# Scores in paired planes: the transposed scores of a windowed attention get one operand of high and low halves, with mask and maximum in the rows below

## The chip, the cores and the metric

One core of a Trainium2 chip. The metric is device time in microseconds for one execution, the median over runs. TensorE (PE in the profile; PEld is its weight load), VectorE (DVE), ScalarE (ACT) and GpSimd (POOL) each run their own program in order and meet at semaphores; SyncE (SP) issues the DMAs. SBUF and PSUM have 128 partitions, called rows here; PSUM's banks hold 512 float32 columns each.

## The reference, cut to what matters

The input is four images of 256 channels and 64 x 64 pixels, float32. Each is normalised in groups, then goes through a block whose three branches are windowed attentions with dilation r = 1, 2, 3: every pixel attends to its 3 x 3 neighbours at distance r, in 8 heads of 32 channels. What the branches give is mixed by a 1x1 convolution, and a convolutional MLP follows.

```python
def _atrous_attn(q, k, v, num_heads, r):
    ...
    qh = q.reshape(B, num_heads, hd, H, W)
    kp = _unfold3(k, r).reshape(B, num_heads, hd, 9, H, W)
    attn = jax.nn.softmax(jnp.einsum('bnchw,bnckhw->bnkhw', qh, kp) * scale, axis=2)
    vp = _unfold3(v, r).reshape(B, num_heads, hd, 9, H, W)
    out = jnp.einsum('bnkhw,bnckhw->bnchw', attn, vp)
...
n1 = _ln(tx, ln1_w, ln1_b)
t1 = tx + _window_attn(n1, qkv1_w, proj1_w, proj1_b, NUM_HEADS, 1)
t2 = tx + _window_attn(n1, qkv2_w, proj2_w, proj2_b, NUM_HEADS, 2)
t3 = tx + _window_attn(n1, qkv3_w, proj3_w, proj3_b, NUM_HEADS, 3)
```

## The kernel before

A loop over the four images runs a front stage (group and layer norm, first convolutions), the attention of the three dilations, a second layer norm and the MLP.

**Blocks.** Attention works on blocks of 8 x 8 queries against the 10 x 10 keys around them, on the dilated lattice. A strip is eight queries high and 8 (r = 1, 2) or 9 (r = 3) blocks wide; `make_strips` gives 25 strips and NB = 209 blocks an image. The 100 x 64 scores of a head contain all pairs; a mask of large negative numbers takes away those that aren't neighbours. Two heads lie side by side in 128 columns, a pair; there are 4 pairs.

**Two halves.** To keep float32 precision, queries, keys, values and weights are stored as two float16 numbers, high and low, and a product is the sum of three (high x high, high x low, low x high).

**One block on TensorE** (`attention`, L832), in iteration n: `scores` of block n (the mask as a product of 400 columns, L761, and four products of high halves, L764); if a strip ended, two projections (tasks "p", L813); `weigh` of block n - 4 (L795); `turn_out` of n - 5, a transpose (L803); `scores_t` of n - 2, the scores again but with keys in rows: six products of 256 columns (L781: two groups of 128 channels, three half combinations each) and four that add the mask and take away the maximum (L785, with constants and the copied maximum in `left_b` and `right_b`); `turn_max` of n - 1, which transposes the row maxima (L772); then the tasks of the block.

**The other engines.** VectorE finds the maximum over the high scores (`take_max`, L1126), copies the transposed maxima into `right_b` (`copy_max`, L1131), and divides by the softmax sum (`normalise`). ScalarE takes the exponentials of `scores_t` twice, once to float16 and once to float32 (L1323, L1324), and copies the output out of PSUM (L1335). GpSimd subtracts them, which gives the low halves of the weights (`low_weights`, L627), and gathers the keys of a block five blocks ahead (`gather`, L619; 6 buffers). Of exponentials and weights there are two buffers. SP fetches the values of a block (L502).

**Tasks.** Queries, keys and values are made by TensorE from the normalised image, a group of rows at a time, into two PSUM banks in turn ("q" and "k", L828, and "v", L819). ScalarE writes the high half (`high_part`), VectorE the low half (`low_part`), then the bank is free. `make_tasks` puts the first queries, all keys and all values of r = 1 ahead of the loop (`BEFORE`, 34 tasks) and spreads the others over the blocks: a strip's slots 1 and 2 make the queries of the next strip, slots 0, 3, 5, 6 values, slots 5 to 7 keys; slot 5 has the projections too. SP writes values to DRAM (L474), from where L502 reads them, and copies queries to the layout of the products (`queries_apart`, L489, 8 DMAs a task), since each head's queries stand in its own 32 rows with zeros elsewhere. SP takes these in the order of the blocks.

Of the kernel before, what the change touches and what calls it, by code (L numbers as in the profile page):

```python
# [112 lines left out]
def make_tasks():  # L113
# [9 lines left out]
    for st in STRIPS:  # L123
        if st.index + 1 < len(STRIPS):
            slots[st.index][1] = [Task("q", STRIPS[st.index + 1].r, st.index + 1, 0)]
            slots[st.index][2] = [Task("q", STRIPS[st.index + 1].r, st.index + 1, 1)]
    for r in (2, 3):
# [7 lines left out]
        for st in old + by_r[r]:  # L135
            free = [i for i in (5, 6, 7, 3, 0) if i not in slots[st.index]]
# [45 lines left out]


# [27 lines left out]
for _n, _w in (("ident", P), ("cdiag", P), ("coff", P), ("mean", P), ("group", P), ("pairI", P), ("mask", 4 * NK),  # L211
               ("left", 4 * NK), ("right", P), ("spread", 4 * P)):
    CO[_n] = (_at, _at + _w)
    _at += _w
# [3 lines left out]
def build(nc, x, wqkv, wproj, wtrans, wconv, wpool, wc1, wc2, wdw, vecs, hvecs, consts, out):  # L218
    with ExitStack() as ctx:
# [24 lines left out]
        pair_b = sb("pair_b", [P, P], BF16)  # L244
        mask_b = sb("mask_b", [P, 4 * NK], BF16)
        left_b = sb("left_b", [96, 4, NK], BF16)
        right_b = sb("right_b", [96, 2, P], BF16)
# [8 lines left out]
        keys = sb("keys", [P, 2, CT, KH_, KW_], F16)  # L256

        room = sb("room", [P, 2 * 2 * CT * NBMAX * 4 * NQ // 2])
        work = sb("work", [P, NV * VROW + 2 * 2 * VROW + 2 * 512 + 2 * 512 + 2 * PAIRS * HD + 2 * CHUNK + NKB * 2 * CT * NK // 2 + CT * NBMAX * NQ])

        QW = 2 * CT * NBMAX * 4 * NQ // 2
        qd = [room[:, i * QW:(i + 1) * QW].bitcast(F16).rearrange("p (s t i h q) -> p s t i h q", s=2, t=CT, i=NBMAX, h=4) for i in range(2)]
# [14 lines left out]
        KBW = 2 * CT * NK // 2  # L277
        kb = [work[:, o + i * KBW:o + (i + 1) * KBW].bitcast(F16).rearrange("p (m n) -> p m n", m=2 * CT) for i in range(NKB)]

        o += NKB * KBW  # L280

        qs = [work[:, o + t * NBMAX * NQ:o + (t + 1) * NBMAX * NQ].bitcast(F16).rearrange("p (s i q) -> p s i q", s=2, i=NBMAX) for t in range(CT)]
# [10 lines left out]
        kflat = keys[:].rearrange("p s t r w -> p (s t r w)").bitcast(F32)  # L293
# [77 lines left out]
        qd_zero, weights_low = sem("qd_zero"), sem("weights_low")  # L371
# [32 lines left out]
        def strips_before(b, at):  # L404

            return b * len(STRIPS) + at
# [1122 lines left out]
```

## Time and profile before

| what | value |
|---|---|
| time, median of 3 runs (lowest, highest) | 5303.61 us (5300.51, 5306.52) |
| the profiled execution: time, span | 5299.2 us, 5297.4 us |
| mean granted TensorE clock | 0.941 |
| busy: PE, PEld | 4646.8 us (88%), 2951.2 us (56%) |
| busy: DVE, ACT, POOL | 3554.5 us (67%), 2506.6 us (47%), 2379.1 us (45%) |
| chain that ended last, by engine | PE 76%, DVE 9%, issue 5%, ACT 4%, POOL 3%, DMA 2% |

Times in the rows are microseconds, or nanoseconds where marked. A line such as L781 is one of the kernel before. A matmul's length in the trace contains the time until its result is out, so matmuls in a row overlap; what a group costs TensorE is the distance from its start to the start of the next. The same holds for ScalarE and VectorE by a tenth of a microsecond. An idle time stands in brackets with what ended it.

### The profile page before, as it was taken

What the parts mean: (1) busy time and instruction counts of PE and PEld (TensorE: products, weight loads), DVE (VectorE), ACT (ScalarE), POOL (GpSimd) and SP (SyncE); (2) the same over time, 40 slices, a digit from 0 to 9 for tenths busy, and PEclk for the clock granted to TensorE, in tenths of its full rate; (3) what the DMA queues carried; (4) which work ended last, traced back from release to release, by engine and by line L of the source; (5) the groups of instructions that cost most, each with busy time, mean ns of one, the idle gap of its engine ahead of it and who ended that gap; (6) DMA issues with size and microseconds to landing.
All of it is one profiled execution on the core that took longest, in us unless ns stands there. A gap on an engine that the chain in (4) does not pass through costs nothing.

```text
span 5297.4 us, 118755 instructions
## 1 busy us (share of the span) xinstructions
PE 4646.8 (88%) x37700; PEld 2951.2 (56%) x37700; DVE 3554.5 (67%) x7981; ACT 2506.6 (47%) x4824; POOL 2379.1 (45%) x2785
## 2 busy tenths in 40 slices
PE   3989999699598999979958999987986899998897
PEld 2467777344246777733424777763433477776343
DVE  4556666599655666669955566667994566665798
ACT  0245555455234555545523555554552355555454
POOL 0025556366203555646610455554660145555565
PEclk6999999899799999989979999998997999999898
DMA  3043333100104333200011333330001233332000
GB/s 145 2 90 69 75 68 68 37 24 24 54 14 88 69 77 65 62 34 32 24 46 28 85 70 77 64 79 13 24 24 46 45 81 68 77 64 69 12 32 21
DMA packets 632624, 284.23 MB, mean 54 GB/s; under 512 B 474244, under 2 KB 611456, under 8 KB 628480
## 3 DMA queue, kind: packets, MB, share of 16 engines
q1 hardware_dynamic: 632064, 277.22, 21.7%
q8 instruction: 295, 4.83, 0.4%
q14 instruction: 265, 2.17, 0.1%
HBM read 148.19 MB, written 74.07 MB: 42 GB/s over the span
## 4 chain that ended last, share of the span: by engine, by line
PE 76%; DVE 9%; issue 5%; ACT 4%; POOL 3%; DMA 2%; SPq 1%; DVEq 0%; POOLq 0%; ACTq 0%
PE bank L781 9%; PE bank L828 8%; PE bank L926 7%; PE bank L813 7%; PE bank L939 6%; PE bank L795 6%; PE bank L910 5%; PE bank L819 4%; DVE bank L1252 4%; PE bank L785 3%; PE bank L761 2%; PE bank L764 2%; PE bank L803 2%; PE bank L730 2%; PE bank L749 2%
## 5 line engine op out<-in xcount | busy, mean ns | idle before, releaser
L627 POOL TENSOR_TENSOR work<-work 100x512 f16<-100x512 f32 x836 | 965.9, 1155 | 1368.0 <-ACT work L1324 1155.7
L1252 DVE SCALAR_TENSOR_TENSOR bank<-keys,dw_w,bank 128x512 f32<-128x512 f32 (+2 forms) x1696 | 1175.1, 704 | 96.4 <-PE bank L926 43.9
L1126 DVE TENSOR_REDUCE mx<-bank 128x4 bf16<-128x400 f32 x836 | 476.6, 570 | 528.7 <-PE bank L764 507.9
L1323 ACT ACTIVATE work<-bank 100x512 f16<-100x512 f32 x836 | 499.3, 597 | 468.8 <-PE bank L785 468.3
L781 PE MATMUL bank<-room,work 128*100 128x256 f16 x5016 | 687.0, 273 | 0.0
L828 PE MATMUL bank<-n,qkv_w 128*128 128x512 f16 x2352 | 577.4, 383 | 41.6 <-DVE n L1120 40.6
L781 PEld LDWEIGHTS bank<-room,work 128*100 128x100 f16 x5016 | 589.1, 131 | 0.1
L939 PE MATMUL bank<-room,keys 128*128 128x512 f16 (+2 forms) x1728 | 418.7, 384 | 155.5 <-POOL room L577 149.0
L926 PE MATMUL bank<-keys,room 128*128 128x512 f16 (+1 forms) x2304 | 542.4, 381 | 12.2 <-POOL keys L570 11.8
L1141 DVE TENSOR_TENSOR work<-bank,rec 64x128 f32<-64x128 f32 x1672 | 482.0, 288 | 40.7 <-DVE rec L1136 0.2
L1324 ACT ACTIVATE work<-bank 100x512 f32<-100x512 f32 x836 | 494.0, 591 | 0.0
L795 PE MATMUL bank<-work 100*128 100x65 f16 x10032 | 446.9, 193 | 29.8 <-POOL work L627 26.8
L1335 ACT ACTIVATE work<-bank 128x128 f32<-128x128 f32 (+2 forms) x836 | 247.8, 296 | 475.3 <-PE bank L803 461.2
L619 POOL COPY work<-keys 128x400 f16<-128x400 f16 x836 | 442.1, 530 | 58.6 <-DVE keys L1152 58.6
L795 PEld LDWEIGHTS bank<-work 100*128 100x128 f16 x10032 | 378.3, 97 | 103.1 <-issue 68.3
L910 PE MATMUL bank<-n,work 128*128 (+1 forms) x1536 | 404.1, 403 | 20.8 <-DVE n L1209 20.8
L577 POOL TENSOR_TENSOR room<-room 128x512 f16<-128x512 f32 (+2 forms) x288 | 301.9, 1049 | 256.7 <-ACT room L1436 256.4
L1435 ACT ACTIVATE room<-bank,hvec 128x512 f16<-128x512 f32 (+2 forms) x288 | 184.2, 640 | 471.9 <-DVE bank L1252 471.9
L926 PEld LDWEIGHTS bank<-keys,room 128*128 128x128 f16 x2304 | 226.1, 99 | 289.1 <-POOL keys L570 17.6
L813 PE MATMUL bank<-work,comp_w 128*128 128x512 f32 x800 | 373.0, 610 | 1.8 <-ACT work L1335 1.8
L939 PEld LDWEIGHTS bank<-room,keys 128*128 128x128 f16 x1728 | 162.0, 104 | 369.4 <-POOL room L577 177.6
L828 PEld LDWEIGHTS bank<-n,qkv_w 128*128 128x128 f16 x2352 | 216.6, 98 | 247.1 <-issue 55.6
(154 smaller groups left out, 7517.8 us busy)
## 6 DMA issues: line engine op xcount, KB each, us to landing
work<-vimg SPq DMA_DIRECT2D x836, 101.6 KB
vimg<-work SPq DMA_DIRECT2D x384, 130.0 KB, 2.5
room<-work SPq DMA_DIRECT2D x1024, 32.0 KB, 2.0
room<-work SPq DMA_DIRECT2D x576, 36.0 KB, 2.1
g<-x_dram SPq DMA_DIRECT2D x8, 2048.0 KB, 9.7
room<-x_dram SPq DMA_DIRECT2D x56, 256.0 KB, 3.0
out_dram<-room SPq DMA_DIRECT2D x56, 256.0 KB, 2.2
room<-diag_halves SPq DMA_DIRECT2D x4, 1536.0 KB, 10.2
```

What stands on the lines that cost most here:

```text
L627: nc.gpsimd.tensor_tensor(ph[n % 2][:, 1], pb[n % 2], ph[n % 2][:, 0], ALU.subtract).then_inc(weights_low, 1)
L781: mm(bk[0:NK, t * 256:(t + 1) * 256], kk[:, s0 * CT + t, :], q[:, s1, t, blk.turn].rearrange("p h q -> p (h q)"), start=(t == 0 and m == 0 ...
L795: last = mm(bank[6][:, j * 65:(j + 1) * 65], ph[n % 2][:, s0, j * P:(j + 1) * P], vb[n % NV][:, s1, j, :], start=(m == 0), stop=(m == 2))
L813: last = mm(to[:, :], comp_w[:, task.r - 1, hp, task.part * P:(task.part + 1) * P], attn[:, hp].rearrange("p r w -> p (r w)"), start=(hp = ...
L828: last = mm(to[:, :], qkv_w[:, s0, task.r - 1, k, col:col + P], n1[:, s1, k, y:y + (QB - 1) * r + 1:r, :], start=(m == 0), stop=(m == 5))
L910: last = mm(bank[3 + m % 2][:, :], c1_w[:, s0, k, j * P:(j + 1) * P], n1[:, s1, k, bass.ds(s * CH_ROWS + m // HT * CH_ROWS, CH_ROWS), :], ...
L926: last = mm(tap_bank[j][:, k0 * W:k1 * W], diag[:, j, k, s0, :], hb16[j % 2][:, s1, k0:k1, k:k + W], start=(i + k == 0), stop=(i == 2 and ...
L939: last = mm(bank[5 + t][:, k0 * W:k1 * W], c2_w[:, s0, j, t * P:(t + 1) * P], h2h[m % 2][:, s1, k0 * W:k1 * W], start=(j == 0 and i == 0), ...
L1141: last = v.tensor_tensor(an[q, n % 2], o_[q, :, HD * hp:HD * hp + HD], rec[q, n % 2, :].unsqueeze(2).to_broadcast([NQ, PAIRS, HD]), ALU.mult)
L1252: last = v.scalar_tensor_tensor(sums, win, dw_w[:, m, k:k + 1], sums, ALU.mult, ALU.add)
L1323: fn(ph[n % 2][:, 0], bank[4 + n % 2][0:NK, :], ACT.Exp, scale=HD ** -0.5)
L1324: fn(pb[n % 2], bank[4 + n % 2][0:NK, :], ACT.Exp, scale=HD ** -0.5).then_inc(exp_done, 1)
```

## The change

**Keys.** The array `keys` held two halves of two channel groups in 128 rows each. It now holds four planes, one for each pair of heads (64 channels): high halves in rows 0 to 63, low halves in rows 64 to 127. A key task therefore writes two planes, its high half in two ScalarE instructions of 64 rows, its low half in two VectorE instructions of 64 rows.

**Operands.** GpSimd gathers two arrays for each block: `kb` (the four planes, 128 rows) and `kw` (again the high halves, 64 rows). Below them `kw` has constant rows 64 to 127: one-hot factors of the mask by row and by column, and one row for each pair's maximum. The queries come in two layouts: `qe` with the high halves in rows 0 to 63, one-hot rows 64 to 79 (copied in once an image by two DMAs) and the transposed maxima in rows 96 to 99; `qf` with the low halves in rows 0 to 63 and the high halves in rows 64 to 127.

**Products.** `scores` is four products of `qe` and `kw` over 96 rows, which contain the mask; L761 is gone. `scores_t` is four products of `kb` with `qf` (high x low and low x high in one) and four of `kw` with `qe` (high x high, mask and maximum), each of 128 columns.

**Maximum.** `turn_max` moves up to stand right behind `scores` and writes into the free end of the scores' own bank. `copy_max` moves from VectorE to ScalarE, one instruction that writes 4 rows of 4 x 128, ahead of `copy_out` and the exponentials; `scores` waits for the copy made two blocks before in place of VectorE's maximum.

**Queries.** Slots 0 and 1 make the queries, values move from slot 0 to slot 2. The first query task of a strip now has 4 DMAs and the second 12.

```diff
-            slots[st.index][1] = [Task("q", STRIPS[st.index + 1].r, st.index + 1, 0)]
-            slots[st.index][2] = [Task("q", STRIPS[st.index + 1].r, st.index + 1, 1)]
+            slots[st.index][0] = [Task("q", STRIPS[st.index + 1].r, st.index + 1, 0)]
+            slots[st.index][1] = [Task("q", STRIPS[st.index + 1].r, st.index + 1, 1)]
...
-                for i in ([i for i in (0, 3, 5, 6) if i in free])[:many]:
+                for i in ([i for i in (2, 3, 5, 6) if i in free])[:many]:
...
-                for h in range(4):
-                    hp = slice(HD * h, HD * h + HD)
-                    for s in range(2):
-                        sp.dma_start(qd[task.at % 2][hp, s, task.part, 0:n, h, :], qs[task.part][hp, s, 0:n, :]).then_inc(q_in[task.part], 16)
+                n, i, t = len(STRIPS[task.at].blocks), task.at % 2, task.part
+                for u in range(2):
+                    for h in range(2):
+                        a = 64 * u + HD * h
+                        sp.dma_start(qe[i][HD * h:HD * h + HD, 2 * t + u, 0:n, h * NQ:(h + 1) * NQ], qs[a:a + HD, t, 0, 0:n, :]).then_inc(q_in[t], 16)
+                if t:
+                    for u in range(2):
+                        for h in range(2):
+                            for s in range(2):
+                                a, to = 64 * u + HD * h, 64 * (s ^ 1) + HD * h
+                                sp.dma_start(qf[i][to:to + HD, u:PAIRS:2, h, 0:n, :], qs[a:a + HD, :, s, 0:n, :]).then_inc(q_in[t], 16)
...
+                sp.wait_ge(qd_zero, b + 1 + START)
+                for i in range(2):
+                    sp.dma_start(qe[i][64:80].rearrange("p j i n -> p (j i) n"), hot[64:80, :].unsqueeze(1).to_broadcast([16, PAIRS * NBMAX, P])).then_inc(hot_in, 16)
...
-                nc.gpsimd.tensor_copy(kb[n % NKB].rearrange("p m (y x) -> p m y x", y=KB),
-                                      keys[:, :, :, y:y + reach:st_.r, x0:x0 + reach:st_.r].rearrange("p s t y x -> p (s t) y x")).then_inc(kb_in, 1)
+                nc.gpsimd.tensor_copy(kb[n % NKB].rearrange("p j (y x) -> p j y x", y=KB),
+                                      keys[:, :, y:y + reach:st_.r, x0:x0 + reach:st_.r])
+
+                last = nc.gpsimd.tensor_copy(kw[n % NKB][0:64].rearrange("p j (y x) -> p j y x", y=KB),
+                                             keys[0:64, :, y:y + reach:st_.r, x0:x0 + reach:st_.r])
+                last.then_inc(kb_in, 1)
...
-                pe.wait_ge(max_done, nth(b, max(n - 1, 0)))
-                mm(bk[:, 0:4 * NK], pair_b[:], mask_b[:], start=True, stop=False)
+                pe.wait_ge(mt_copied, nth(b, max(n - 1, 0)))
                 for j in range(PAIRS):
-                    t, u = j // 2, j % 2
-                    last = mm(bk[:, j * NK:(j + 1) * NK], q[:, 0, t, blk.turn, 2 * u:2 * u + 2, :].rearrange("p h q -> p (h q)"),
-                              kk[:, t, :], start=False, stop=(j == PAIRS - 1))
+                    last = mm(bk[:, j * NK:(j + 1) * NK], q[0:MAXROW, j, blk.turn, :], kw[n % NKB][0:MAXROW, j, :], start=(j == 0), stop=(j == PAIRS - 1))
...
-                for t in range(CT):
-                    for m, (s0, s1) in enumerate([(0, 0), (0, 1), (1, 0)]):
-                        mm(bk[0:NK, t * 256:(t + 1) * 256], kk[:, s0 * CT + t, :], q[:, s1, t, blk.turn].rearrange("p h q -> p (h q)"),
-                           start=(t == 0 and m == 0), stop=False)
+                for j in range(PAIRS):
+                    mm(bk[0:NK, j * P:(j + 1) * P], kb[n % NKB][:, j, :], qf[t_ % 2][:, j, :, blk.turn, :], start=(j == 0), stop=False)
                 pe.wait_ge(mt_copied, nth(b, n + 1))
                 for j in range(PAIRS):
-                    last = mm(bk[0:NK, j * P:(j + 1) * P], left_b[:, j, :], right_b[:, n % 2, :], start=False, stop=(j == PAIRS - 1))
+                    last = mm(bk[0:NK, j * P:(j + 1) * P], kw[n % NKB][:, j, :], qe[t_ % 2][:, j, blk.turn, :], start=False, stop=(j == PAIRS - 1))
...
+            for i in range(NKB):
+                v.tensor_copy(kw[i][64:P].rearrange("p j n -> p (j n)"), cc("under")[64:P, :])
...
-                    last = v.tensor_tensor(lo, from_[:, :].rearrange("p (r w) -> p r w", w=W), hi, ALU.subtract)
+                    for u in range(2):
+                        plane = keys[:, 2 * task.part + u, y:y + CH_ROWS, HALO:HALO + W]
+                        last = v.tensor_tensor(plane[64:P], from_[64 * u:64 * u + 64, :].rearrange("p (r w) -> p r w", w=W), plane[0:64], ALU.subtract)
...
+            def copy_max(b, blk):
+
+                n = blk.index
+                act.wait_ge(mt_ready, nth(b, n + 1))
+                fn(qe[blk.strip.index % 2][MAXROW:MAXROW + PAIRS, :, blk.turn, :],
+                   bank[n % 2][MAXROW:MAXROW + PAIRS, 448:448 + P // 2].bitcast(BF16).unsqueeze(1).to_broadcast([PAIRS, PAIRS, P]),
+                   ACT.Copy, scale=MAX_SCALE).then_inc(mt_copied, 1)
...
-                    last = fn(keys[:, 0, task.part, y:y + CH_ROWS, HALO:HALO + W], from_[:, :].rearrange("p (r w) -> p r w", w=W), ACT.Copy)
+                    for u in range(2):
+                        last = fn(keys[0:64, 2 * task.part + u, y:y + CH_ROWS, HALO:HALO + W], from_[64 * u:64 * u + 64, :].rearrange("p (r w) -> p r w", w=W), ACT.Copy)
...
+                    if 0 <= n - 1 < NB:
+                        copy_max(b, BLOCKS[n - 1])
```

## Rows read from the trace of the kernel before

**Rows 1.** Stretches: us, busy PE PEld DVE ACT POOL (x instructions), granted clock, DMA share, GB/s

```profile
255.00:309.00 54.00, 49.13 (x299) 28.06 (x300) 23.82 (x52) 19.83 (x33) 2.37 (x5) 0.96 0.37 75
345.00:957.00 612.00, 598.64 (x6833) 464.81 (x6830) 393.41 (x1241) 343.29 (x764) 326.81 (x399) 1.00 0.32 69
```

**Rows 2.** Who waited for whom: us in total, times, longest

```profile
POOL work L627 <- ACT work L1324: 1155.7, 773, 9.5
```

**Rows 3.** TensorE in order of time: start us, us, engine, line, operation

```profile
403.21 1.47 PE L819 MATMUL bank<-qkv_w,n 128*128 128x256 f16 x12
404.52 0.33 PE L761 MATMUL bank<-mask_b,pair_b 128*128 128x400 bf16 x1
404.69 0.34 PE L764 MATMUL bank<-work,room 128*128 128x100 f16 x4
...
405.38 0.82 PE L781 MATMUL bank<-room,work 128*100 128x256 f16 x6
406.03 0.39 PE L785 MATMUL bank<-right_b,left_b 96*100 96x128 bf16 x4
406.26 0.22 PE L772 MATMUL bank<-identb,mx 128*128 128x128 bf16 x1
406.33 0.33 PE L761 MATMUL bank<-mask_b,pair_b 128*128 128x400 bf16 x1
```

**Rows 4.** Groups by line and shape: busy us, mean ns, idle before

```profile
L785 PEld LDWEIGHTS bank<-right_b,left_b 96*100 96x100 bf16 x3344 | 291.5, 125 | 0.0
```

**Rows 5.** GpSimd in order of time, saturated

```profile
267.38 2.37 POOL L619 COPY work<-keys 128x400 f16<-128x400 f16 x5 [14.47 <-DVE keys L1152]
318.39 1.16 POOL L627 TENSOR_TENSOR work<-work 100x512 f16<-100x512 f32 x1 [48.63 <-PE bank L785]
319.48 0.52 POOL L619 COPY work<-keys 128x400 f16<-128x400 f16 x1
319.96 1.15 POOL L627 TENSOR_TENSOR work<-work 100x512 f16<-100x512 f32 x1
```

**Rows 6.** Groups by line and shape, GpSimd's two-input operations

```profile
L627 POOL TENSOR_TENSOR work<-work 100x512 f16<-100x512 f32 x836 | 965.9, 1155 | 1368.0 <-ACT work L1324 1155.7 <-PE bank L785 194.8 <-PE bank L795 17.5
...
L570 POOL TENSOR_TENSOR keys<-keys 128x512 f16<-128x512 f32 x256 | 297.9, 1164 | 47.0 <-POOL keys L560 47.0
```

**Rows 7.** TensorE in order of time, the projections about one strip of dilation 3

```profile
838.09 3.66 PE L813 MATMUL bank<-work,comp_w 128*128 128x512 f32 x8
...
862.04 3.66 PE L813 MATMUL bank<-work,comp_w 128*128 128x512 f32 x8
```

**Rows 8.** Groups by line and shape, VectorE's copy of the maximum

```profile
L1131 DVE COPY right_b<-bank 4x128 bf16<-4x128 bf16 x836 | 172.9, 207 | 74.0 <-PE bank L772 70.4
```

**Rows 9.** ScalarE in order of time, the two exponentials of a block

```profile
403.35 0.60 ACT L1323 ACTIVATE work<-bank 100x512 f16<-100x512 f32 x1 [0.60 <-PE bank L785]
403.85 0.59 ACT L1324 ACTIVATE work<-bank 100x512 f32<-100x512 f32 x1
```

**Rows 10.** The page's costliest groups, ScalarE's copy of the output

```profile
L1335 ACT ACTIVATE work<-bank 128x128 f32<-128x128 f32 (+2 forms) x836 | 247.8, 296 | 475.3 <-PE bank L803 461.2
```

**Rows 11.** All engines in order of time, a key task of the first stage

```profile
286.57 1.46 PE L828 MATMUL bank<-n,qkv_w 128*128 128x512 f16 x6
...
288.06 0.60 ACT L1352 ACTIVATE keys<-bank 128x512 f16<-128x512 f32 x1 [0.62 <-PE bank L828]
...
288.70 0.69 DVE L1152 TENSOR_TENSOR keys<-bank,keys 128x512 f16<-128x512 f32 x1 [0.46 <-ACT keys L1352]
...
289.61 1.46 PE L828 MATMUL bank<-n,qkv_w 128*128 128x512 f16 x6
```

**Rows 12.** SP's DMA issues in order of time: start us, us

```profile
452.93 5.26 SPq L489 DMA_DIRECT2D room<-work  x8
458.31 0.82 SPq L502 DMA_DIRECT2D work<-vimg  x1
...
466.27 1.28 SPq L474 DMA_DIRECT2D vimg<-work  x2
```

More of the change, by code:

```diff
@@ L210 @@
 _at = 0
-for _n, _w in (("ident", P), ("cdiag", P), ("coff", P), ("mean", P), ("group", P), ("pairI", P), ("mask", 4 * NK),
-               ("left", 4 * NK), ("right", P), ("spread", 4 * P)):
+for _n, _w in (("ident", P), ("cdiag", P), ("coff", P), ("mean", P), ("group", P), ("hot", P),
+               ("under", 4 * NK), ("spread", 4 * P)):
     CO[_n] = (_at, _at + _w)
@@ L243, in build @@
         centre = sb("centre", [P, 2, P], F16)
[L244 to L247, printed above, removed]
+        hot = sb("hot", [P, P], F16)
         mx = sb("mx", [P, 2, P], BF16)
@@ L996, in _ @@
             v.tensor_copy(centre[:, 1, :], cc("coff"))
-            v.tensor_copy(pair_b[:], cc("pairI"))
-            v.tensor_copy(mask_b[:], cc("mask"))
-            v.tensor_copy(left_b[:].rearrange("p j n -> p (j n)"), cc("left")[0:96, :])
-            for i in range(2):
-                v.tensor_copy(right_b[:, i, :], cc("right")[0:96, :])
+            v.tensor_copy(hot[64:80, :], cc("hot")[64:80, :])
+            for i in range(NKB):
+                v.tensor_copy(kw[i][64:P].rearrange("p j n -> p (j n)"), cc("under")[64:P, :])
             link(v.tensor_tensor(tsum_w[:], tr_w[:, 2:4, :], tr_w[:, 4:6, :], ALU.add))
@@ L1150, in low_part @@
                     y = HALO + task.at * CH_ROWS
-                    hi, lo = (keys[:, s, task.part, y:y + CH_ROWS, HALO:HALO + W] for s in range(2))
-                    last = v.tensor_tensor(lo, from_[:, :].rearrange("p (r w) -> p r w", w=W), hi, ALU.subtract)
+                    for u in range(2):
+                        plane = keys[:, 2 * task.part + u, y:y + CH_ROWS, HALO:HALO + W]
+                        last = v.tensor_tensor(plane[64:P], from_[64 * u:64 * u + 64, :].rearrange("p (r w) -> p r w", w=W), plane[0:64], ALU.subtract)
                 elif task.kind == "v":
@@ L1471, in constants @@
     put("group", np.kron(np.eye(P // per), np.full((per, per), 1 / per)).astype(np.float32))
-    i64 = np.eye(NQ, dtype=np.float32)
-    put("pairI", np.concatenate([i64, i64], 1))
-    mask = np.full((QB, QB, KB, KB), -1e30, np.float32)
-    for y in range(QB):
-        for x in range(QB):
-            mask[y, x, y:y + 3, x:x + 3] = 0
-    mask = mask.reshape(NQ, NK)
-    put("mask", np.tile(mask, (1, 4)))
-    left = np.zeros((96, 4, NK), np.float32)
-    for j in range(4):
-        left[j, j] = -1
-        left[32:96, j] = mask
-    put("left", left.reshape(96, 4 * NK))
-    right = np.zeros((96, P), np.float32)
-    right[32:96] = np.concatenate([i64, i64], 1)
-    put("right", right)
+    hot = np.zeros((P, 2, QB, QB), np.float32)
+    under = np.zeros((P, PAIRS, KB, KB), np.float32)
+    for i in range(QB):
+        hot[64 + i, :, i, :] = FAR
+        hot[72 + i, :, :, i] = FAR
+        outside = np.array([0 if i <= k <= i + 2 else -FAR for k in range(KB)], np.float32)
+        under[64 + i] = outside[:, None]
+        under[72 + i] = outside[None, :]
+    for j in range(PAIRS):
+        under[MAXROW + j, j] = -1 / MAX_SCALE
+    put("hot", hot.reshape(P, P))
+    put("under", under.reshape(P, 4 * NK))
     spread = np.zeros((P, 4, P), np.float32)
```

66 lines of the change are left out of this document (33 added, 33 removed).

## The prediction

> **What bounds the kernel now.** I read the busy time by stretch first, then who waited for whom, then one block on TensorE in order of time. From 345 to 957 us, nearly the whole attention loop of the first image, TensorE is busy 598.64 of 612 us at a granted clock of 1.00, GpSimd 326.81, ScalarE 343.29, VectorE 393.41 [rows 1]. So TensorE sets the pace there, and the three others have between a third and a half of the time free. The wait table agrees: the longest wait of all is GpSimd's, before the low half of the weights (L627), for ScalarE's second exponential, 1155.7 us [rows 2]. GpSimd stands idle because blocks come slowly, not because it has nothing to take over.
>
> One block on TensorE takes 1.81 us from L761 to the next L761 (404.52 to 406.33) [rows 3]. Of it the mask matmul L761 takes 0.17 us, the six products of 256 columns L781 0.65, the four of mask and maximum L785 0.23. A task (twelve L819 or six L828) adds 1.31 (403.21 to 404.52). There are 209 blocks in an image and four images.
>
> **TensorE's part.** Removed: L761, the six L781, the four L785: 0.17 + 0.65 + 0.23 = 1.05 us. Added: eight products of 128 columns, with 100-column weights. That is the shape of L785, which does four in 0.23, so eight cost 0.46. A block then takes 1.81 - 1.05 + 0.46 = 1.22 us, 0.59 less. Over 209 blocks that is 123 us an image, if nothing else becomes late.
>
> The row under L785 says how sure 0.46 is: its weight load lasts 125 ns [rows 4], yet the four products follow each other 0.23 / 4 = 57 ns apart, so the load lies beside the product before it. The Trainium skill (TensorE: Matmul & The Clock Gate, Back-to-back issue gap) gives some 81 ns for each load-and-product pair of 128 columns in a long stream. By that the eight would cost 0.65 us, and a block 1.41. The trace disagrees with its 57 ns, but over four pairs, not eight.
>
> **GpSimd's part: the second gather.** Saturated, GpSimd starts its gather 1.09 us after the low weights (318.39 to 319.48), is free for the next 0.48 later (319.48 to 319.96), and runs five gathers in 2.37 us, 0.47 each [rows 5]. The new gather has 64 rows instead of 128 and as many elements in each. A half gather is not in the trace. Bounds: half, 0.24, if cost went by rows; 1.16, the two-input L627, if it went badly. The nearest rows say that rows don't matter: the same operation costs 1155 ns on 100 rows (L627) and 1164 on 128 (L570) [rows 6]. I take 0.47. GpSimd then needs 1.09 + 0.48 + 0.47 = 2.04 us a block, 426 an image: less than the loop, but more than the 1.22 us of a block that has no task behind it.
>
> That is the wait which replaces the work. The weighing of block n (L795) needs the low weights of n, which need the exponentials of n, made two blocks before; there are two buffers, so GpSimd can't run further ahead. By the planner's table 89 of the 209 blocks have neither a task nor a projection. In each TensorE can lose 2.04 - 1.22 = 0.82 us, 73 an image. A projection (L813, 3.5 us) lets GpSimd finish everything open, and the next block is then free of this wait: 24 x 0.82 = 20 back. Some of it is paid already: a strip of dilation 3 lasts 862.04 - 838.09 = 23.95 us [rows 7], and its TensorE work is 9 x 1.81 + 3.5 + 2 x 1.31 = 22.4; 1.5 us in each of the seven last strips make 11. So the new loss is 73 - 20 - 11 = 42 us an image.
>
> **ScalarE and VectorE.** The copy of the maximum leaves VectorE (207 ns each, L1131) [rows 8], which waits for matmuls anyway: worth nothing. On ScalarE it is now 4 rows of 4 x 128 elements. ScalarE starts a 512-element activation 0.50 us before the next (403.35 to 403.85) [rows 9]. Bounds: 0.30, the 128-element L1335 (296 ns, all its forms) [rows 10], if the broadcast were free; 1.18, four of those, if each row cost its own. I take 0.50, the row of the same length. A block then costs ScalarE 2 x 0.50 + 0.20 (L1335, 0.30 less the same overlap of 0.10) + 0.50 = 1.70 us: under GpSimd's 2.04. Queued behind the copy are copy_out, the exponentials and through them GpSimd; what waits for it is scores two blocks on, since the transposed maximum now lies in that bank. Two exponentials and a key's high part (two pieces of 0.50) ahead of it take 2 us, about a block's time, so scores waits in the blocks in which the low weights would be late as well: one wait at two places, not counted twice.
>
> **The first stage of attention** (255 to 309 us) makes 2 queries, 16 key planes and 16 value halves over two banks. A key's bank goes: L828 starts 286.57, ScalarE 288.06 for 0.60, VectorE 288.70 for 0.69, next L828 289.61 [rows 11], so 1.49 + 0.64 + 0.69 + about 0.06 = 2.88 us is the least. The change makes both copies in two pieces of 64 rows and the full 512 elements; VectorE may start only after the second. One more ScalarE piece is 0.50, one more VectorE piece 0.69, so the bank's cycle becomes 4.07. Pairs of value and key come every 3.04 now. 11 pairs x 1.03 = 11, and the five keys ahead of them 5 x (4.07 - 2.88) / 2 = 3: some 14 us an image lost, on the path, since the loop can't start before. If rows did halve the pieces, nothing is lost; that is the other bound. The two GpSimd rows on 100 and 128 rows speak for the full price here too. In the loop the same pieces lie beside other work.
>
> **SP's queue.** Queries took 2 x 8 DMAs a strip, now 4 and 12. Eight take 5.26 us, 0.66 each; a fetch of values 0.82, two DMAs of values out 1.28 [rows 12]. A strip thus costs SP 16 x 0.66 + 8 x 0.86 + 2 x 1.4 = 20.2 us, against TensorE's new 8 x 1.22 + 3.5 + 6 x 1.31 = 21.1: just under. The eight DMAs into the new right-hand operand have another shape; between 0.64 and 0.82, the other two shapes of these rows, I take the same 0.66. In the first two strips there are four value tasks, 23 us for SP, so I count 5 us an image of the gain as not reached. The two DMAs of one-hot rows wait for the cleared queries as the first queries do: nothing. Setup casts 6 x 400 columns in place of some 1200; six at most of L1152's 0.69 are 4 us, once, and I count 1 for the difference.
>
> The moved steps: the transpose of the maximum now comes before weighing and its input was ready a block ago; the queries are made a block earlier, the values two blocks later, with the same counts. Nothing on either side.
>
> **The sum.** Loop: 123 - 42 - 5 = 76 us an image; first stage 14 back; 62 x 4 - 1 = 247. The profiled execution took 5299.2 us (span 5297.4 and 1.8 around it), 4.4 under the median 5303.6. 5303.6 - 247 = 5057; I say **5055 us**. The granted clock is part of it: 1.00 in the loop, 0.96 in the first stage [rows 1]. My gaps are under a microsecond, so I keep it; 0.96 in the loop would cost some 4% of its 490 us of TensorE work, 80 in all.
>
> **Rivals.**
> - GpSimd stays hidden (half the rows at half the price, waits absorbed): 123 - 14 = 109 an image, 4868. For it: GpSimd's idle 1368 us before L627 [rows 6]. Against it: two buffers.
> - The stream of eight goes at 81 ns a pair: 0.19 us more in the 120 blocks with tasks, 23 an image, 5147. Against it: 57 ns in rows.
> - The copied maximum costs 1.18: ScalarE gets 343 + 200 x 1.18 + 16 = 595 us in a loop of 612, so the loop gains 17 at most, and the first stage takes 14 of them: 5290. Against it: one instruction, and L1324's row for its length.
> - Scores waits for the copy in task blocks too, since the high part lies ahead of it: 0.3 us in 120 blocks, 36 an image, 5200.
> - Slower: SP's queue becomes the bound. At 1.4 us for each of the eight new DMAs a strip costs SP 26.1 us, as much as a strip takes now (25.9); each 0.1 above it costs 8 x 0.1 x 25 x 4 = 80 us. At 1.6, with the first stage, about 5500. Against it: 0.66 for today's shape and 0.82 for the worst.
>
> **How the numbers follow.** Forecast 0.55 (own range 4990 to 5120), GpSimd hidden 0.10, 81 ns 0.10, scores waiting 0.12, dear copy 0.07, SP 0.06. For 8 in 10 the range reaches half way to the hidden case, over the 81 ns and to the scores case: 4950 to 5190. No change means within 0.2%, 10 us, what a measurement of this kernel can tell: 0.04 of the dear copy lies there, and 0.01 beyond. Faster 0.89, same 0.04, slower 0.07.
>
> **What would show it.** Right: a block without a task near 2 us on TensorE, one with a task near 2.5; the eight products at 0.46; GpSimd above three quarters busy in the loop and its wait for ScalarE at half or less; new waits of TensorE for low weights and for the copied maximum; keys in the first stage every 4 us. Wrong: eight products at 0.65, gathers of 64 rows at 0.25 or 0.9, an activation of the maximum over 0.7, DMA issues over 1 us, or scores waiting for queries at the start of a strip.

## The result and the profile after

The changed kernel takes 5150.0 us (median of four runs, 5149.58 to 5151.05) beside 5303.85 of the kernel before: ratio 0.9711, 95% interval 0.9694 to 0.9727. That is 154 us less; 247 were forecast. The time lies inside the range (4950 to 5190) and 95 us off the point (5055), so the terms of the sum are wrong by that much on balance.

In the profiled execution the span is 5148.2 us. The page's first part, and of its costliest groups those that the steps name (columns: busy us, mean ns, idle time before them and what ended it):

```profile
PE 4226.5 (82%) x35192; PEld 2539.7 (49%) x35192; DVE 3569.5 (69%) x7339; ACT 3008.8 (58%) x5852; POOL 2767.1 (54%) x3621
...
PE 49%; ACT 17%; issue 13%; DVE 10%; POOL 5%; SPq 3%; DMA 2%; ACTq 0%; DVEq 0%; POOLq 0%
...
L651 POOL TENSOR_TENSOR work<-work 100x512 f16<-100x512 f32 x836 | 965.5, 1155 | 810.9 <-ACT work L1335 676.4
L815 PE MATMUL bank<-work 100*128 100x65 f16 x10032 | 453.7, 195 | 92.5 <-POOL work L651 81.0
L1341 ACT ACTIVATE room<-bank 4x512 f16<-4x512 bf16 x836 | 493.4, 590 | 23.4 <-PE bank L794 3.2
L639 POOL COPY work<-keys 128x400 f16<-128x400 f16 x836 | 443.4, 530 | 69.3 <-DVE keys L1165 69.3
L788 PE MATMUL bank<-work,room 96*128 96x100 f16 x3344 | 290.3, 208 | 191.9 <-ACT room L1341 183.6
L642 POOL COPY work<-keys 64x400 f16<-64x400 f16 x836 | 443.9, 531 | 0.0
```

In the chain that ended last TensorE has gone from 76% to 49%, and ScalarE from 4% to 17%. One new wait of TensorE stands in the groups and one that has grown: its scores (L788) wait 183.6 us for the copied maximum (L1341), its weighing (L815) 81.0 us for the low weights (L651), 26.8 in the kernel before. GpSimd's wait for ScalarE is 676.4 us where [rows 2] has 1155.7. The gather of 64 rows (L642) takes 531 ns, that of 128 rows (L639) 530 (0.47 from one to the next in [rows 5]).

The stretches of the first image that answer to [rows 1], first stage and loop (us, busy PE, PEld, DVE, ACT, POOL, granted clock, DMA share, GB/s):

```profile
256.00:327.00 71.00, 50.30 (x304) 28.62 (x304) 34.48 (x68) 29.37 (x49) 4.69 (x10) 0.96 0.32 65
345.00:920.00 575.00, 503.23 (x6325) 371.52 (x6326) 393.13 (x1091) 463.13 (x1014) 424.35 (x605) 0.98 0.38 88
```

In the loop TensorE now has 72 us of 575 without work, where it had 13 of 612. ScalarE's busy time has risen by 120 us to 463, GpSimd's by 98 to 424.

TensorE, two blocks with a task and one without (start us, us, engine, line; idle time in brackets):

```profile
445.04 0.39 PE L802 MATMUL bank<-room,work 128*100 128x128 f16 x4
445.26 0.39 PE L805 MATMUL bank<-room,work 128*100 128x128 f16 x4
445.49 1.46 PE L847 MATMUL bank<-n,qkv_w 128*128 128x512 f16 x6
446.78 0.35 PE L788 MATMUL bank<-work,room 96*128 96x100 f16 x4
...
449.28 0.35 PE L788 MATMUL bank<-work,room 96*128 96x100 f16 x4
...
450.25 0.39 PE L805 MATMUL bank<-room,work 128*100 128x128 f16 x4
451.93 0.34 PE L788 MATMUL bank<-work,room 96*128 96x100 f16 x4 [1.29 <-ACT room L1341]
```

The eight products take 445.49 - 445.04 = 0.45 us (0.46 forecast from [rows 3]). The block with a task lasts 449.28 - 446.78 = 2.50 (2.53 forecast). The block after the two key tasks has no task; its matmuls need 1.21 (2.50 less the task's 446.78 - 445.49 = 1.29), but it lasts 451.93 - 449.28 = 2.65, because scores stand 1.29 us for the copy.

ScalarE at about the same time (start us, us):

```profile
452.46 0.60 ACT L1335 ACTIVATE work<-bank 100x512 f32<-100x512 f32 x1
453.09 0.59 ACT L1341 ACTIVATE room<-bank 4x512 f16<-4x512 bf16 x1
453.70 0.28 ACT L1354 ACTIVATE work<-bank 128x128 f32<-128x128 f32 x1
453.87 0.59 ACT L1334 ACTIVATE work<-bank 100x512 f16<-100x512 f32 x1
454.35 0.60 ACT L1335 ACTIVATE work<-bank 100x512 f32<-100x512 f32 x1
```

Read the distances between starts. From one exponential to the next it is 0.48, as it was 0.50 in [rows 9]; but from L1335 to the copy L1341 it is 0.63, and from the copy to L1354 0.61. Neither the instruction ahead of the copy nor the copy itself lets the next one begin before its end. A block without a task thus costs ScalarE 454.35 - 452.46 = 1.89 us, not the 1.70 of the prediction.

Where the loop's gain went is seen by the kind of block. The table is worked out from the first image's timeline of TensorE, from the start of one block's scores to the start of the next (L761 before, L788 after):

| blocks | before: mean, median | after: mean, median | sum before to after | forecast of the difference |
|---|---|---|---|---|
| 96 with tasks, no projection | 3.13, 3.09 us | 2.78, 2.51 | 300.9 to 266.5: -34 | 96 x 0.59 - 5 = -52 |
| 88 without either | 2.07, 1.91 | 2.00, 1.89 | 182.6 to 175.6: -7 | 88 x 0.59 - 42 = -10 |
| 24 with a projection | 6.19 | 5.63 | 148.6 to 135.2: -13 | 24 x 0.59 = -14 |

Blocks without a task have a median of 1.89 us, the same as ScalarE's block, and in truth gained nothing: the -7 is one stop at the start of the loop before, a block of 9.0 us. Of the blocks with tasks most last 2.51 as forecast, but 18 hold 26 us more among them, half of it in two stops in the first strips. Without the stops, then, blocks without a task are some 10 us an image short of the forecast, and blocks with tasks some 9 (47 gained of 57).

The two waits of TensorE in the first image's loop, from 326 to 750 us (us in total, times, longest):

```profile
PE bank L788 <- ACT room L1341: 38.4, 42, 8.9
PE bank L815 <- POOL work L651: 3.2, 9, 0.4
```

And from 750 to 904:

```profile
PE bank L815 <- POOL work L651: 13.9, 29, 0.9
PE bank L788 <- ACT room L1341: 9.0, 15, 1.6
```

The wait for the copy (47.4 us in all, 13 of them the two stops) belongs mostly to the first 18 strips, the wait for the low weights (17.1) to the last seven, where blocks without a task stand three and more in a row. In the timeline no block of this image has both.

The first stage, a key task as in [rows 11]:

```profile
286.57 1.47 PE L847 MATMUL bank<-n,qkv_w 128*128 128x512 f16 x6 [1.42 <-DVE keys L1165]
288.07 1.21 ACT L1372 ACTIVATE keys<-bank 64x512 f16<-64x512 f32 x2 [2.29 <-PE bank L847]
289.31 1.40 DVE L1165 TENSOR_TENSOR keys<-bank,keys 64x512 f16<-64x512 f32 x2 [2.01 <-ACT keys L1372]
290.77 1.47 PE L847 MATMUL bank<-n,qkv_w 128*128 128x512 f16 x6 [1.42 <-DVE keys L1165]
```

A bank's turn is 290.77 - 286.57 = 4.20 us (4.07 forecast). From the first task to the first scores it takes 326.8 - 256.2 = 70.6 us, where it took 54.1: 16.5 an image lost, 14 forecast.

### The profile page after: what moved, and what is told of

Its sections match the earlier page's. It is cut to its first block, busy times and chain, and to the rows that moved or that the text cites. A ratio compares the mean times of both kernels' runs of the same rounds, so it can differ in the third digit from the quotient of the medians.

```text
span 5148.2 us, 113401 instructions
## 1 busy us (share of the span) xinstructions
PE 4226.5 (82%) x35192; PEld 2539.7 (49%) x35192; DVE 3569.5 (69%) x7339; ACT 3008.8 (58%) x5852; POOL 2767.1 (54%) x3621
## 4 chain that ended last, share of the span: by engine, by line
PE 49%; ACT 17%; issue 13%; DVE 10%; POOL 5%; SPq 3%; DMA 2%; ACTq 0%; DVEq 0%; POOLq 0%
PE bank L945 7%; PE bank L832 7%; PE bank L958 6%; PE bank L929 5%; PE bank L847 5%; DVE bank L1263 4%; ACT room L1341 4%; ACT work L1334 3%; POOL work L651 3%; ACT work L1335 3%; PE bank L754 2%; PE bank L773 2%; PE bank L769 2%; PE bank L759 2%; ACT work L1354 2%
## 5 line engine op out<-in xcount | busy, mean ns | idle before, releaser
L651 POOL TENSOR_TENSOR work<-work 100x512 f16<-100x512 f32 x836 | 965.5, 1155 | 810.9 <-ACT work L1335 676.4
L815 PE MATMUL bank<-work 100*128 100x65 f16 x10032 | 453.7, 195 | 92.5 <-POOL work L651 81.0
L1341 ACT ACTIVATE room<-bank 4x512 f16<-4x512 bf16 x836 | 493.4, 590 | 23.4 <-PE bank L794 3.2
L1335 ACT ACTIVATE work<-bank 100x512 f32<-100x512 f32 x836 | 498.5, 596 | 0.0
L639 POOL COPY work<-keys 128x400 f16<-128x400 f16 x836 | 443.4, 530 | 69.3 <-DVE keys L1165 69.3
L815 PEld LDWEIGHTS bank<-work 100*128 100x128 f16 x10032 | 391.4, 98 | 179.8 <-issue 101.8
L788 PE MATMUL bank<-work,room 96*128 96x100 f16 x3344 | 290.3, 208 | 191.9 <-ACT room L1341 183.6
L642 POOL COPY work<-keys 64x400 f16<-64x400 f16 x836 | 443.9, 531 | 0.0
L1354 ACT ACTIVATE work<-bank 128x128 f32<-128x128 f32 (+2 forms) x836 | 248.4, 297 | 311.0 <-PE bank L822 293.2
```

The costliest lines, as they stand in the source:

```text
L651: nc.gpsimd.tensor_tensor(ph[n % 2][:, 1], pb[n % 2], ph[n % 2][:, 0], ALU.subtract).then_inc(weights_low, 1)
L815: last = mm(bank[6][:, j * 65:(j + 1) * 65], ph[n % 2][:, s0, j * P:(j + 1) * P], vb[n % NV][:, s1, j, :], start=(m == 0), stop=(m == 2))
L1335: fn(pb[n % 2], bank[4 + n % 2][0:NK, :], ACT.Exp, scale=HD ** -0.5).then_inc(exp_done, 1)
L1341: fn(qe[blk.strip.index % 2][MAXROW:MAXROW + PAIRS, :, blk.turn, :], bank[n % 2][MAXROW:MAXROW + PAIRS, 448:448 + P // 2].bitcast(BF16).un ...
```

## The experiments

All times stand beside 5150.0 us of the changed kernel; each ratio is to the kernel before, run on the same chip.

**The reader's side of the copy.** The maxima are put into columns 0 to 3, so that the copy reads rows 0 to 3:

```diff
- v.tensor_reduce(mx[:, n % 2, MAXROW:MAXROW + PAIRS], ...
+ v.tensor_reduce(mx[:, n % 2, 0:PAIRS], ...
- bank[n % 2][MAXROW:MAXROW + PAIRS, 448:448 + P // 2]...
+ bank[n % 2][0:PAIRS, 448:448 + P // 2]...
```

> The copy of the maxima reads them from rows 0 to 3 of PSUM instead of rows 96 to 99 (the maxima are written to columns 0 to 3 before they are turned); it still writes rows 96 to 99 of the query tile, and the result is the same. Theory A, ScalarE as a whole sets the loop of the changed kernel, and its copy costs 0.74 us of ScalarE's order instead of the 0.50 that I took, because ScalarE lets nothing overlap an instruction whose input does not begin at row 0 (the rows on either side are 0.61 to 0.63 apart, the exponentials 0.48): the gap before and behind the copy falls to about 0.50, 0.13 to 0.24 us less in each of 836 blocks, and the time falls by 60 to 100 us to 5050 to 5090. Rival A2, the gap comes from the 16-bit input, the repeated read or the shifted write: 5150, gaps of 0.6 stay. Theory B, GpSimd with its second gather sets the loop (what the prediction said): 5150 with or without the gap.

Measured: 5149.45 us, ratio 0.9707 (0.9691 to 0.9724), no change. The distances stay (L1335 at 454.05, the copy at 454.67, the next at 455.28). Reading from row 0 alone doesn't restore the overlap; my theory of the cause fell in this form.

**Both sides at row 0.** As above, and the copy writes rows 0 to 3:

```diff
- fn(qe[blk.strip.index % 2][MAXROW:MAXROW + PAIRS, :, blk.turn, :],
+ fn(qe[blk.strip.index % 2][0:PAIRS, :, blk.turn, :],
```

> The copy of the maxima reads rows 0 to 3, as in the first run, and also writes rows 0 to 3 of the query tile instead of rows 96 to 99 (so the maxima are not subtracted and query rows are overwritten; the exponentials are scaled down). Theory S' (a start row other than 0 on either side, read or written, ends the overlap; the first run changed only the read side): the instructions around the copy come 0.48 to 0.50 us apart instead of 0.61 to 0.63, 0.13 to 0.24 us less in 836 blocks, of which 40% to all come off the end: 5050 to 5110. Theory W (the form of the copy: four rows, 16-bit input, one row read four times): gaps of 0.6 stay, 5150.

Measured: 5076.76 us, ratio 0.9580 (0.9564 to 0.9596), 73 us less. ScalarE in this run:

```profile
452.59 0.57 ACT L1335 ACTIVATE work<-bank 100x512 f32<-100x512 f32 x1
453.47 0.60 ACT L1377 ACTIVATE work<-bank 128x512 f16<-128x512 f32 x1 [0.31 <-PE bank L847]
453.97 0.57 ACT L1341 ACTIVATE room<-bank 4x512 f16<-4x512 bf16 x1
454.44 0.25 ACT L1354 ACTIVATE work<-bank 128x128 f32<-128x128 f32 x1
454.60 0.57 ACT L1334 ACTIVATE work<-bank 100x512 f16<-100x512 f32 x1
```

The copy now comes 0.50 after its predecessor and the next 0.47 after it, with the same four rows, 16-bit input and repeated read. The run before read from row 0 and wrote from row 96, without overlap; so the start row of the written side decides about it by itself, and 0.50 was the right price only for a copy that begins at row 0 on both. This run also scales the exponentials differently; so does the next one, and there the copy keeps its distances of 0.63 and 0.61. Of the 16 us by which the first image's loop falls (577 to 561), 13 lie in the blocks without a task, whose mean goes from 2.00 to 1.85 us, and 2 in those with tasks.

**The second piece of a key's high half, read from rows 0 to 63.**

```diff
- from_[64 * u:64 * u + 64, :]
+ from_[0:64, :]
```

> The second piece of the high half of the keys reads rows 0 to 63 of PSUM, as the first does, instead of rows 64 to 127 (so the keys are not the right ones; the exponentials are scaled down). It tells why the two pieces take 1.21 us, without the overlap that two exponentials have (0.48 apart). Theory S (an instruction whose rows do not start at 0 overlaps nothing; the second piece alone breaks this): the two starts come 0.48 us apart, some 0.13 to 0.25 us less per key task, 48 an image: 5100 to 5140. Theory W (it is something else, such as what is written): the pair still takes 1.21, 5150.

Measured: 5127.01 us, ratio 0.9669 (0.9653 to 0.9686), 23 us less:

```profile
290.86 1.08 ACT L1372 ACTIVATE keys<-bank 64x512 f16<-64x512 f32 x2 [2.08 <-PE bank L847]
```

Two pieces in 1.08 instead of 1.21 us. A start at row 64 on the read side alone ends the overlap too. One rule holds for both instructions.

**How much of the copy costs.** The columns of one pair instead of four, and no copy at all:

```diff
- fn(qe[...][MAXROW:MAXROW + PAIRS, :, blk.turn, :], bank[n % 2][...].to_broadcast([PAIRS, PAIRS, P]), ...
+ fn(qe[...][MAXROW:MAXROW + PAIRS, 0:1, blk.turn, :], bank[n % 2][...].to_broadcast([PAIRS, 1, P]), ...
```

> The copy writes the 128 columns of one pair instead of the 512 of four (the other three pairs go without their maxima, and the exponentials are scaled down so that they stay finite). Theory A (ScalarE sets the loop): the copy takes about 0.28 instead of 0.59 us, as ScalarE's other 128-column copy does, so 0.3 us less in each of 836 blocks, of which the sums of ScalarE's rows leave about 140 us: 5010, and TensorE's waits for the copy fall. Theory B (GpSimd): 5150 within 10 us. Theory C (TensorE's wait for this copy ahead of the scores, whatever else ScalarE has to do): a copy that ends 0.3 us sooner takes up to 0.3 x 836 = 250 us, 4900 to 5010.

```diff
- fn(qe[...][MAXROW:MAXROW + PAIRS, :, blk.turn, :], bank[n % 2][...], ACT.Copy, scale=MAX_SCALE).then_inc(mt_copied, 1)
+ act.sem_inc(mt_copied, 1)
```

> ScalarE does no copy of the maxima at all: in its place in ScalarE's order stands only the signal (the maxima are not subtracted; the exponentials are scaled down). This is the whole price of having the copy on ScalarE, which the prediction put at nothing. Theory A (ScalarE as a whole): taking 0.31 us from each copy gave 27 us an image, so some 0.74 us gives 40 to 65 an image, 160 to 260 us: 4890 to 4990. If only the part over 0.5 us costs (the prediction's sum with the copy mis-sized): 20 us an image, 5070, the value of the run that restored the overlap.

Measured: one pair 5052.04 us (ratio 0.9533, 0.9517 to 0.9549), no copy 5048.65 (0.9518, 0.9502 to 0.9534). The mean of a block without a task falls from 2.00 us to 1.77 and 1.68. That is 98 and 101 us less, where theory A had 140 and 160 to 260, theory B nothing and theory C up to 250; by the other reading of the run with no copy, that only the part over 0.50 costs, it would have been 80. So ScalarE does hold the loop back, but the gain ends early: the whole price of the copy on ScalarE is 101 us, and the first 0.3 us of it are worth 98. Then something else is late: without the copy the blocks with tasks rise from 2.78 to 2.86 in the first image. With the overlap restored GpSimd is already seen at work, weighing (L815) of TensorE waiting for it block by block, 1.91 to 2.08 us apart, as GpSimd's 2.04 of the prediction:

```profile
800.91 0.53 PE L815 MATMUL bank<-work 100*128 100x65 f16 x12 [0.60 <-POOL work L651]
802.99 0.53 PE L815 MATMUL bank<-work 100*128 100x65 f16 x12 [0.72 <-POOL work L651]
804.90 0.55 PE L815 MATMUL bank<-work 100*128 100x65 f16 x12 [0.55 <-POOL work L651]
```

That view is of the run with both sides at row 0. In the first image's loop weighing waits 17.1 us for the low weights in the changed kernel, 21.8 in this run, and 23.7 with no copy at all.

**GpSimd's second gather cut to a quarter.**

```diff
- kw[n % NKB][0:64].rearrange(...), keys[0:64, :, ...]
+ kw[n % NKB][0:64, 0:many].rearrange(...), keys[0:64, 0:many, ...]   # many = PAIRS if n < NKB else 1
```

> From the seventh block of each image on, GpSimd's second gather takes one plane of keys instead of four (three pairs then score with stale keys under the mask rows). Its 0.53 us fall to about 0.17. Theory B (the prediction's: 89 blocks without a task are set by GpSimd's turn of 2.04 us, which gives back 42 us an image): 89 x 0.36 x 4 = 128 us less, 5020. Theory A (ScalarE): GpSimd has room, 5140 to 5150.

Measured: 5142.07 us, ratio 0.9699 (0.9683 to 0.9716): 8 us less, 2 an image, where the prediction's 42 would have returned most of their 168. The blocks without a task keep their 2.01 us. So GpSimd's 2.04 us does not set the changed kernel, though weighing waits for it in the last strips.

**The order on ScalarE.** The copy ahead of the tasks' high parts:

```diff
- for task in BY_BLOCK.get(n - 1, []): high_part(b, task)
  if 0 <= n - 1 < NB: copy_max(b, BLOCKS[n - 1])
+ for task in BY_BLOCK.get(n - 1, []): high_part(b, task)
```

> ScalarE does its copy of the maxima ahead of the tasks' high parts instead of behind them; all the same instructions. Theory C (the scores of a block with a task wait for a copy that stands behind 0.5 to 1.2 us of that task's work, one of the prediction's rivals): some 120 blocks of an image by 0.3 to 0.6 us, 140 to 290 us less, 4860 to 5010. Theory A (ScalarE as a whole): the sum of its work is unchanged, and the tasks' banks come free later; no gain, 5140 to 5190.

Measured: 5183.47 us, ratio 0.9779 (0.9762 to 0.9795), 33 us more. In the changed kernel, scores' wait for the copy in the first image's loop is 47.4 us in 57 places; in the timeline 51 of these, with 32.5 us, lie behind a block without a task and only six behind a task, nearly all of their 14.9 us being two stops at the start of the loop (below). So the rival "scores waits in task blocks too" had the right instruction and the wrong blocks: in a block with a task TensorE is busy for 2.5 us and ScalarE's copy is done by then. In this run that wait is 16.6 us, but TensorE waits more elsewhere (10.4 us for VectorE's normalising, 2.8 before; 9.1 in its transpose of the output for ScalarE's copy_out), and the whole is slower. So the place in the order is not what costs. That it is ScalarE's sum fits this run and the two without the copy, but the order alone does not show it.

**One of the two pieces of a key task.**

```diff
- for u in range(2):
+ for u in range(1):     # on ScalarE and on VectorE
```

> Each key task does only the first of its two pieces on ScalarE and on VectorE (half of the key planes stay zero). This measures what halving the keys' evictions by rows costs. ScalarE 0.6 us and VectorE 0.69 us less per key task: 16 tasks in the first stage, 32 in the loop of an image. If the first stage is set by the two pieces, it falls from 70.6 to 54 to 56 us, as before the change (15 us x 4 = 60 us). In the loop, theory A (ScalarE as a whole): 32 x 0.6 = 19 us less ScalarE, of which 40 to 100% come off the end (the onepair run gave 40% of what it took from ScalarE): 8 to 19 us x 4. Together 90 to 140 us: 5010 to 5060. If only the first stage feels them: 5090.

Measured: 5016.13 us, ratio 0.9460 (0.9444 to 0.9475), 134 us less (90 to 140 were expected). The first stage is back at 54.4 us, so 16 us an image there are the halved evictions alone. The loop falls by 18 us an image: "in the loop the same pieces lie beside other work" was wrong.

**VectorE's first piece behind ScalarE's first.**

```diff
+ if u == 0: last.then_inc(first_high, 1)                 # ScalarE, behind its first piece
+ dve.wait_ge(halved if u else first_high, ...)           # VectorE, ahead of each low piece
```

> VectorE's first low piece of a key task starts when ScalarE has written the first high piece, not both; the result is the same. If the key bank's turn in the first stage (TensorE, then 1.21 us ScalarE, then 1.40 us VectorE, one behind the other) sets that stage, about 0.6 us of each of 16 key tasks goes: 9 to 10 us an image, 5110. If a bank's engine is the bound and not its chain: 5150.

Measured: 5122.13 us, ratio 0.9660 (0.9644 to 0.9676), 28 us below the changed kernel (40 were expected). It leaves the computation as it is and is the fastest kernel here that does all of it. The bank's turn is 3.59 us:

```profile
286.59 1.47 PE L851 MATMUL bank<-n,qkv_w 128*128 128x512 f16 x6 [0.81 <-DVE keys L1174]
288.09 1.22 ACT L1381 ACTIVATE keys<-bank 64x512 f16<-64x512 f32 x2 [1.60 <-PE bank L851]
288.72 1.40 DVE L1174 TENSOR_TENSOR keys<-bank,keys 64x512 f16<-64x512 f32 x2 [1.40 <-ACT keys L1381]
290.18 1.47 PE L851 MATMUL bank<-n,qkv_w 128*128 128x512 f16 x6 [0.81 <-DVE keys L1174]
```

VectorE starts 0.63 us behind ScalarE instead of 1.24, and the first stage takes 62.3 us instead of 70.6.

**The copy on VectorE, for odd blocks, for all, and for odd blocks with the signal above.** VectorE does it behind its reduction of the next block:

```diff
+ take_max(b, n)
+ copy_max(b, BLOCKS[n - 1])    # VectorE: tensor_scalar of 4x512 by MAX_SCALE
```

> The copy of the maxima is done by ScalarE for even blocks and by VectorE for odd blocks, behind VectorE's reduction of the next block; the result is the same. Theory A: ScalarE has 0.74 us less in half of the blocks, 77 us an image, of which the run with one pair's columns leaves 40%: 30 us an image, 120 in all, less what VectorE's 0.6 us per two blocks gives back: 5030 to 5100. Theory B (GpSimd) or theory C (the wait ahead of the scores, wherever the copy is done): 5150.

> All copies of the maxima are done by VectorE; the result is the same. VectorE then has a block of 0.57 + 0.58 + 0.18 + about 0.6 = 1.93 us, as long as ScalarE's is now with its copy, and its work on tasks is the longer of the two. Theory A in its wider form (the loop is set by how evenly ScalarE and VectorE are loaded): no gain over the changed kernel, 5130 to 5230. If ScalarE alone sets the loop: as without the copy, 4900 to 5000.

> Two edits that leave the result the same, together: copies of the maxima on ScalarE and VectorE by turns, and VectorE's first low piece of a key task behind the first high piece. The second alone gave 28 us, nearly all of it in the first stage, where there are no copies; so the two should add up: 5000 to 5070, and about 28 below the run with the turns alone.

Measured: odd blocks 5175.41 us (0.9759, 0.9743 to 0.9776); all 5291.13 (0.9981, 0.9971 to 0.9991); odd blocks with the signal 5139.26 (0.9698, 0.9681 to 0.9714). All three are slower than I expected; only the signal's own part holds, 36 us between the first and the third. VectorE's order in the run with all copies, one block with a value or query task:

```profile
562.67 0.56 DVE L1143 TENSOR_REDUCE mx<-bank 128x4 bf16<-128x400 f32 x1
563.27 0.43 DVE L1148 TENSOR_SCALAR room<-bank 4x512 f16<-4x512 bf16 x1
563.73 0.18 DVE L1155 RECIPROCAL rec<-bank 128x4 f32<-128x4 f32 x1
563.95 0.59 DVE L1160 TENSOR_TENSOR work<-bank,rec 64x128 f32<-64x128 f32 x2
564.57 0.76 DVE L1176 TENSOR_TENSOR work<-bank,work 128x256 f16<-128x256 f32 x2
565.24 0.56 DVE L1143 TENSOR_REDUCE mx<-bank 128x4 bf16<-128x400 f32 x1
```

The copy takes 0.43 us there, less than the 0.6 I had put down, and yet the block comes to 565.24 - 562.67 = 2.57 us, over TensorE's 2.51: VectorE has become the bound in the blocks with tasks, which had been TensorE's. The blocks without a task lose too, from 2.00 to 2.14 on average in the first image, the two stops at its start left out; what they wait for was not followed up. With half of the copies TensorE's weighing waits 21.1 us an image for VectorE's normalising, where it waited 2.8; in the table's terms, the stops at the start left out, the blocks without tasks gain some 10 us, and those with tasks lose 20.

## Why the prediction was right and wrong

Right: the bound before (TensorE), its part (0.45 for eight products, 2.50 for a block with a task), the price of the new gather (0.48 from its start to the next operation), the first stage within 2.5 us an image. On the products the Trainium skill (TensorE: Matmul & The Clock Gate, Back-to-back issue gap) has some 81 ns a pair; the trace has 0.45 / 8 = 56 ns here also in the stream of eight, so that rival falls. Of the first stage's 2.5 us, 1.8 are the overlap again: with the second piece read from row 0 the stage takes 68.8 us.

Wrong, the step that failed: ScalarE's copy at no price in the sum. It rested on two readings. The first is "I take 0.50, the row of the same length", hence "a block 1.70 us: under GpSimd's 2.04". The copy's length was right (0.59 beside 0.60), but the overlap of 0.1 that [rows 9] shows on either side isn't had by an instruction that begins at row 96; the block is 1.89. By the Trainium skill (ScalarE: Activation LUTs, What ACT_TABLE_LOAD costs), back-to-back activations overlap by some 93 ns. The trace agrees roughly for those that begin at row 0 (0.60 long, 0.48 apart) and not for the others.

This size alone does not explain the miss, since 1.89 is under 2.04 too. The second reading is that scores waits "in the blocks in which the low weights would be late as well: one wait at two places, not counted twice". The waits lie in different blocks: of 47.4 us for the copy 38.4 come before 750 us, of 17.1 for the low weights 13.9 behind it, and no block of the first image has both. So the path through ScalarE had to be counted beside GpSimd's. It is worth 73 us of 5150 for the lost overlap and 101 for the whole copy, while cutting GpSimd's second gather to a quarter gave back 8.

Wrong the other way: the 42 us an image of GpSimd, on top of 11 counted as paid before. Weighing waits 17.1 us an image for the low weights, and 23.7 even without the copy. That a block without a task costs 2.04 is seen in the last strips, where such blocks follow each other; elsewhere most are shorter, and the median is 1.89. That GpSimd catches up in the blocks with tasks between them is my reading, which no run tests. The blocks without a task thus lost almost all of TensorE's gain, as forecast, but mainly to ScalarE: that they came out "near 2 us" is luck, and so is part of the time's place inside the range, since two misses of opposite sign offset each other.

For the same reason the 73 us are not simply 73 of the 95: in the first image 13 us of the loop's gain lie in the blocks without a task, where some 10 were short, and only 2 in the blocks with tasks, where some 9 were. Of these 9, 4.8 are waits for the low weights in nine blocks at the start of a strip, and 2.8 two blocks at a lower clock (last section).

Of the signs named ahead, two were missed narrowly: GpSimd is busy for 424 of 575 us, 74% and not above three quarters, and its wait for ScalarE fell to 676.4 of 1155.7, 59% and not half. None of the signs for being wrong pointed at the failed step: the one for the copy, over 0.7, asked for its length, which is 0.59.

"In the loop the same pieces lie beside other work" left out that tasks load the same engine: ScalarE comes out of a key task late, and the block behind it pays (1.29 us at 451.93). The second pieces cost 18 us an image in the loop. Some of it should be the same time as the copy's, since both are ScalarE's; no run takes both away.

SP's queue: the eight DMAs into the right-hand operand take 0.77 each, not the 0.66 of [rows 12], and the first strips show the price, about as large as counted. SP in order of time, and ScalarE and TensorE behind it:

```profile
341.51 6.13 SPq L505 DMA_DIRECT2D room<-work  x8
347.69 0.81 SPq L518 DMA_DIRECT2D work<-vimg  x1
348.64 1.28 SPq L484 DMA_DIRECT2D vimg<-work  x2
...
351.96 0.60 ACT L1366 ACTIVATE work<-bank 128x512 f16<-128x512 f32 x1 [9.90 <-DMA vimg<-work]
...
353.31 0.49 PE L788 MATMUL bank<-work,room 96*128 96x100 f16 x4 [8.94 <-ACT room L1341]
```

The values go out (L484) only behind the queries' DMAs; ScalarE waits 9.90 us for them with the copy queued behind, and scores 8.94. With a second stop of 4.11 us it makes 13 us an image. The loop before had such a stop of 7, so the change adds 6; I had counted 5.

What stays open: how the last 22 us to the forecast (5076.76 against 5055) divide between the remaining copy, the pieces, GpSimd and the clock, since the gather was not cut in a kernel without the copy. A kernel that does the whole computation with its maxima at row 0 of the operands was not tried; it would have to move the queries and keys out of these rows. Nor was a kernel whose scores don't wait for the copy, since the maximum would need another bank.

## What to carry to other kernels

When work leaves the bounding engine, add up the next engine's whole order in the stretches that the tasks load and in those that they don't: a block without a task pays for the tasks before it. Two waits may be counted as one only if they fall in the same blocks: look block by block. Price an instruction by the distance to its neighbours in the trace, not by its length, and look whether the row that you borrow has the same start rows. An engine with a third of its time free on average (VectorE here) can still be full in just the blocks to which one wants to move work.

## What the hardware showed

- ScalarE: two activations that begin at row 0 of what they read and write come 0.48 us apart at 512 columns. If one of the two begins at row 64 or 96 on either side, the distance is 0.60 to 0.63, its whole length (shown by the changed kernel and the runs with the read side alone and both sides at row 0).
- On ScalarE, VectorE and GpSimd 64 rows cost here what 128 do: 598 ns beside 604 in the kernel before for a key's high piece, 692 beside 694 for its low piece, 531 beside 530 for the gathers. For GpSimd the Trainium skill (GPSIMD Engine Reference, Instruction dispatch) states that each of its cores works on its own 16 rows, and that all get the same instruction; the two gathers' times agree.
- The same copy of 4 rows by 512 took 0.59 us on ScalarE and 0.43 on VectorE.
- After the stop of 8.94 us TensorE's granted clock was 0.50, its 1.2 GHz level, from 353 to 357 us: the group L788 took 0.49 us instead of 0.34. It was 0.51, the same level, from 654.0 to 657.4 and from 701.7 to 705.2 us; ahead of the first of these TensorE had waited 0.80, 0.53 and 0.26 us between 650.7 and 654.1. The two blocks there last 4.48 and 4.50 us, where the block in the same place of its strip at 607.26 lasts 3.11: 2.8 us an image together, an estimate of some 11 of the 95 us if each image loses as much. From 345 to 920 us the clock was 0.98, where the prediction kept 1.00.
